# A scan kernel whose recurrence goes by 64 tokens instead of 128, with two chunks side by side on the partitions

## The chip, the cores and the metric

The kernel runs on the eight cores of one Trainium2 chip. Each core has TensorE (matrix products and transposes; PE in the profile, with its weight loads as PEld), VectorE (DVE), ScalarE (ACT) and GpSimd (POOL), an SBUF of 128 partitions, and PSUM banks into which TensorE writes. SyncE (SP) starts the transfers. The eight cores work on one image each and exchange nothing. The metric is the device time of the slowest core in microseconds (us).

## The reference, cut to what matters

Layer 0 is a selective state-space layer of the Mamba-2 kind over the 4096 tokens (64x64 pixels) of an image with 384 channels. After a group norm and an input projection to 1580 columns (z, x, B, C, dt), a 3x3 depthwise convolution with silu gives x, B and C, and the recurrence runs over 12 heads of 64 channels with a state of 16:

```python
A_cumsum = jnp.cumsum(A, axis=-1)                   # within a chunk
L = jnp.exp(segsum(A))                              # decay from token s to token l >= s
Y_diag = jnp.einsum('bclhn,bcshn,bhcls,bcshp->bclhp', Cm, Bm, L, X)
decay_states = jnp.exp(A_cumsum[:, :, :, -1:] - A_cumsum)
states = jnp.einsum('bclhn,bhcl,bclhp->bchpn', Bm, decay_states, X)
...
state_decay_out = jnp.exp(A_cumsum)
Y_off = jnp.einsum('bclhn,bchpn,bhcl->bclhp', Cm, states, state_decay_out)
Y = (Y_diag + Y_off).reshape(b, seqlen, h, p)
...
y = y + x_inner * D_param[None, None, :, None]
y = (y - mu) * jax.lax.rsqrt(var + 1e-05) * gamma + beta
y = y * jax.nn.silu(z)
y = y @ W_out
```

Here X is x times dt and A is dt times a negative number per head. The chunk length changes only how the sum is split between Y_diag (inside a chunk) and Y_off (through the state that enters the chunk): any length gives the same Y. Layer 1 (a group norm and box sums over width and channels) follows; the change doesn't touch it.

## The kernel before

A core holds its image in SBUF. After the group norm the scan goes over eight tiles of 512 tokens (eight image rows), and each tile over four blocks of 128 tokens. In block s the kernel finishes the recurrence of 128 tokens, and beside it does a share of the work of other tiles: the input projection of the next tile (two of six channel chunks in blocks 0 and 1, the B/C projection in block 2), the z projection (even blocks), the output projection (odd blocks), and the convolution of the next tile on VectorE. Matrix products in fp32r take one pass; fp32 products take two, and show as two instructions.

Every engine has a written order of its own: `slot(t, u, i)` is written once per engine and walked over all blocks, and semaphores link the engines. Nothing reorders at run time, so an engine that waits holds back all that stands behind it.

On **TensorE** a block is (lines of the profile): transposes of x (L726) and of B (L727), the product of C and B (L731); three decay products for four heads each (L753, 512 columns, two parts each, into two PSUM buffers `ring[0]` and `ring[1]`), with a projection between the second and third; `middle()`, a z or output projection (L582, L595); transposes of the scaled C (L761) into `ring[1]`; transposes of the last block's y (L604); perhaps another input projection (L541); then the sum of y in PSUM: `direct` (L699, x times D), `of_state` (L704, the state's share Y_off, through `state_diag`, in which the state stands spread over heads), and 12 `mixed` products (L711, one head each, Y_diag) with `late` projections between; at last the state product (L791), which gives what the block adds to the state.

On **ScalarE** (all through a helper, L872): the exponential of the decay sums into `mix`, `y_norm`, the copy of C (`cs`), `spread_state` (three copies into `state_diag`), silu of z (`gate`), `y_scale` (`y_affine`), `x_high` (the high part of x for the projection, `x_hi`), and evictions of projections.

On **VectorE**: `bc_m` (C times B, masked, L1322), `bc_scaled` (B and C with decays, L1323), `x_dt` (L1326); convolution steps (L1164, `conv_part`), `mix` times `bc_m` (L1338), more convolution steps; `gained` (the state product masked, L1349) and the state's update (L1353); the statistics of y (L1361 to L1369).

On **GpSimd**: `mask_decays`, six affine selects in a block that spread `a` over 128 tokens below the diagonal for the decay products (L451), `ln_root` (L422, L424), `gate_rows` (gate times y, L432) and in odd blocks `xz_low` (L437).

The decay mask writes one of two buffers:

```python
a = src[:, n * HG:(n + 1) * HG]
e.affine_select(a_tri[:, n % 2, part].rearrange("p (h l) -> p h l", h=HG),
                a.unsqueeze(2).to_broadcast([P, HG, P]), pattern=[[0, HG], [1, P]], base=0,
                channel_multiplier=-1, compare_op=ALU.is_ge, fill=0.0).then_inc(a_tri_ready, 1)
```

Of the kernel before, what the change touches and what calls it, by code (L numbers as in the profile page):

```python
# [49 lines left out]
NG = HEADS // HG  # L50
Q = 32
# [53 lines left out]
CONSTS = ["w_dt", "neg_a", "dt_bias", "ident", "after", "w_xbc", "w_bc", "w_conv", "b_conv", "upto", "ones"]  # L105
# [19 lines left out]
def build(nc, A):  # L125
    with ExitStack() as ctx:
# [22 lines left out]
        gained = sb("gained", SG, SJ, P)  # L149
# [4 lines left out]
        upto = sb("upto", P, P)  # L154
        ident = sb("ident", P, P)
# [16 lines left out]
        e_all = sb("e_all", SG, NSUB, SJ)  # L172
# [21 lines left out]
        a_tri = sb("a_tri", P, 2, 2, HG * P, dtype=F32R)  # L194
        mix = sb("mix", P, NG, HG * P)
        mix_flat = mix[:].rearrange("p j n -> p (j n)")
        after, ones = mix_flat[:, 0:P], mix_flat[:, P:2 * P]
        groups_at = 2 * P + KC * GROUPS
        to_group = mix_flat[:, 2 * P:groups_at].rearrange("p (k g) -> p k g", k=KC)
        from_group = mix_flat[0:GROUPS, groups_at:groups_at + C]  # L200

        bc_m = sb("bc_m", P, P)
# [10 lines left out]
        e_total = y[0:SG, 0:NSUB * HEADS]  # L213
# [3 lines left out]
        state = sb("state", SG, SJ, P)  # L217
        state_diag = sb("state_diag", SG, SJ, HB)
# [139 lines left out]
        def _(e):  # L358
            for counted in out_stored:
# [3 lines left out]
                b_conv=b_conv[:], chan=chan[:], d_chan=d_chan[:], head_mask=head_mask[:], c_sel=c_sel[:], pair_mask=pair_mask[:], dt_bias=dt_bias[:], neg_a=neg_a[:], upto=upto[:],  # L363
# [37 lines left out]
        def _(e):  # L401
            for counted in (y_rstd, l1_out, rows_gated):
                e.sem_inc(counted, START)
# [22 lines left out]
            def gate_rows(sp, t, i):  # L426

                h = i // 2
                e.wait_ge(y_scaled, START + sp + 1)
                e.wait_ge(z_stored, START + (t * 2 + h) * Z_PARTS + 3)  # L430
                v = gate[:, h, :, (i % 2) * P:(i % 2 + 1) * P]
                e.tensor_tensor(v, v, y_affine[:], ALU.mult).then_inc(rows_gated, 1)  # L432

            def xz_low(n):

                e.wait_ge(xz_hi_ready, n + 1)
                e.tensor_tensor(xz_lo[:], xb[:, :, n * HALF:(n + 1) * HALF], xz_hi[:].bitcast(F32),  # L437
                                ALU.subtract).then_inc(xz_lo_ready, 1)

# [24 lines left out]
            for j in range(2):  # L464
                mask_decays(j)

            def slot(t, u, i, first=False, top=False, left=0):
# [4 lines left out]
                if s + 1 < NSUB:  # L472
                    for j in range(2):
                        mask_decays((s + 1) * NG + j)
# [1008 lines left out]
```

## Time and profile before

| | before |
|---|---|
| median of 3 runs | 906.0 us (904.47 to 906.15) |
| profiled execution | 905.44 us |
| its span on the slowest core (core 4) | 903.6 us |
| spans of the eight cores | 900.1 to 903.6 us |
| mean granted TensorE clock of the cores | 0.971 to 0.980 |
| scan, eight tiles: transposes of x, first to last | 97.9 to 730.2 us |

The profile is of one execution on the slowest core. The span runs from the first to the last instruction; the profiled execution's own time is 1.84 us longer. Busy times are shares of that span. In the timelines a row is a group of like instructions that follow one another: its start, the time from its start to its end, and, in brackets, for how long the engine was idle before it and whose instruction ended that.

### The profile page before, as it was taken

What the parts mean: (1) busy time and instruction counts of PE and PEld (TensorE: products, weight loads), DVE (VectorE), ACT (ScalarE), POOL (GpSimd) and SP (SyncE); (2) the same over time, 40 slices, a digit from 0 to 9 for tenths busy, and PEclk for the clock granted to TensorE, in tenths of its full rate; (3) what the DMA queues carried; (4) which work ended last, traced back from release to release, by engine and by line L of the source; (5) the groups of instructions that cost most, each with busy time, mean ns of one, the idle gap of its engine ahead of it and who ended that gap; (6) DMA issues with size and microseconds to landing.
All of it is one profiled execution on the core that took longest, in us unless ns stands there. A gap on an engine that the chain in (4) does not pass through costs nothing.

```text
span 903.6 us, 15169 instructions; the slowest of 8 cores (900.1 to 903.6 us)
## 1 busy us (share of the span) xinstructions
PE 825.6 (91%) x5726; PEld 703.5 (78%) x5726; DVE 718.4 (80%) x1118; ACT 555.7 (62%) x1086; POOL 384.2 (43%) x389
## 2 busy tenths in 40 slices
PE   0599699999999999999999999999998998699996
PEld 0255477888888888888888888888877877599995
DVE  5789489888989898988989898989885431389896
ACT  0362667657766768576677667685665552288885
POOL 2216534344445434544444454345434411055655
PEclk9999699999999999999999999999999998699998
DMA  8600000000000000000000000000000000011111
GB/s 274 205 1 1 0 2 1 1 19 1 18 18 1 19 1 18 2 18 1 18 1 18 18 1 19 1 19 1 19 1 18 18 2 22 17 45 62 54 54 70
DMA packets 17623, 24.42 MB, mean 27 GB/s; under 512 B 2800, under 2 KB 14096, under 8 KB 17168
## 3 DMA queue, kind: packets, MB, share of 16 engines
q1 hardware_dynamic: 17552, 23.46, 8.0%
q8 instruction: 46, 0.75, 0.4%
q14 instruction: 25, 0.20, 0.1%
HBM read 17.16 MB, written 6.29 MB: 26 GB/s over the span
## 4 chain that ended last, share of the span: by engine, by line
PE 67%; DVE 19%; ACT 4%; issue 4%; POOL 2%; DMA 2%; SPq 1%; DVEq 0%; POOLq 0%; ACTq 0%
PE proj L595 10%; PE proj L541 8%; PE proj L582 8%; DVE conv_out L1164 8%; PE y_sums L711 7%; PE turned L832 5%; PE y_sums L699 3%; PE y_sums L704 3%; PE ring L753 3%; PE ring L842 3%; PE y_sums L842 2%; DVE bc_acc L1196 2%; PE proj L528 2%; DMA xb<-in_x 2%; PE turned L604 2%
## 5 line engine op out<-in xcount | busy, mean ns | idle before, releaser
L1164 DVE SCALAR_TENSOR_TENSOR conv_out<-conv_in,w_conv,conv_out 128x512 f32<-128x512 f32 x336 | 287.9, 920 | 0.0
L451 POOL TENSOR_SCALAR_AFFINE_SELECT a_tri<-a_hi 128x512 fp32r<-128x512 f32 x96 | 76.0, 792 | 169.7 <-PE ring L753 169.7
L432 POOL TENSOR_TENSOR gate<-gate,y_affine 128x768 f32<-128x768 f32 x32 | 78.4, 2450 | 121.2 <-ACT y_affine L872 121.2
L595 PE MATMUL proj<-gate,w_out 128*128 128x256 f32 x540 | 127.2, 386 | 0.0
L595 PEld LDWEIGHTS proj<-gate,w_out 128*128 128x128 f32 x540 | 101.4, 192 | 13.4
L711 PEld LDWEIGHTS y_sums<-x_dt,mix 128*128 128x128 f32 x768 | 97.7, 191 | 14.1 <-DVE mix L1338 5.7
L711 PE MATMUL y_sums<-x_dt,mix 128*128 128x64 f32 x768 | 96.6, 269 | 2.0 <-DVE mix L1338 2.0
L872 ACT ACT_TABLE_LOAD x66 | 84.7, 1283 | 2.5 <-PEq L1475 1.3
L1349 DVE TENSOR_TENSOR gained<-ring,pair_mask 96x256 f32<-96x256 f32 x32 | 13.4, 418 | 89.1 <-PE ring L791 89.1
L872 ACT ACTIVATE gate<-proj 128x512 f32<-128x512 f32 x48 | 28.4, 592 | 86.1 <-PE proj L582 86.1
L451 POOL TENSOR_SCALAR_AFFINE_SELECT a_tri<-a_lo 128x512 fp32r<-128x512 f32 x96 | 80.3, 836 | 0.0
L872 ACT ACTIVATE mix<-ring 128x512 f32<-128x512 f32 x96 | 53.7, 592 | 31.7 <-PE ring L753 31.7
L872 ACT ACTIVATE y_affine<-turned,chan 128x128 f32<-128x128 f32 x192 | 70.2, 463 | 1.0 <-PE turned L604 1.0
L1338 DVE TENSOR_TENSOR mix<-mix,bc_m 128x512 f32<-128x512 f32 x96 | 65.7, 735 | 5.1 <-ACT mix L872 5.0
L753 PE MATMUL ring<-a_tri,after_r 128*128 128x512 f32 x192 | 59.3, 418 | 8.4 <-ACT mix L872 5.5
L437 POOL TENSOR_TENSOR xz_lo<-xb,xz_hi 128x768 fp32r<-128x768 f32 x15 | 32.8, 2184 | 79.5 <-ACT xz_hi L872 79.5
L872 ACT ACTIVATE cs<-ring 96x256 f32<-96x256 f32 x32 | 12.2, 381 | 71.3 <-PE ring L761 71.3
L582 PE MATMUL proj<-xz_hi,w_z_hi 128*128 128x256 f32 x288 | 54.1, 296 | 0.0
L832 PE MATMUL turned<-xres,conv_out 128*128 128x128 f32 x384 | 50.2, 282 | 0.4 <-ACT conv_out L872 0.4
L872 ACT ACTIVATE conv_out<-proj 128x384 f32<-128x384 f32 x86 | 36.3, 493 | 22.2 <-PE proj L823 22.2
L582 PE MATMUL proj<-xz_hi,w_z_lo 128*128 128x256 f32 x288 | 49.7, 281 | 0.0
L582 PE MATMUL proj<-xz_lo,w_z_hi 128*128 128x256 f32 x288 | 49.6, 280 | 0.0
(175 smaller groups left out, 1844.7 us busy)
## 6 DMA issues: line engine op xcount, KB each, us to landing
xb<-in_x SPq DMA_DIRECT2D x8, 768.0 KB, 12.3
xres<-in_x SPq DMA_DIRECT2D x16, 384.0 KB, 3.5
out<-gate SPq DMA_DIRECT2D x32, 192.0 KB, 1.9
gate<-in_w_xbc SPq DMA_DIRECT2D x1, 1152.0 KB, 10.1
conv_out<-in_w_z SPq DMA_DIRECT2D x1, 1152.0 KB, 8.5
w_out<-in_w_out SPq DMA_DIRECT2D x1, 1152.0 KB, 12.3
xres<-in_band_c SPq DMA_DIRECT2D x1, 220.5 KB, 2.9
mix<-in_to_group SPq DMA_DIRECT2D x2, 48.0 KB, 8.1
```

Source lines behind the costliest of these rows:

```text
L432: e.tensor_tensor(v, v, y_affine[:], ALU.mult).then_inc(rows_gated, 1)
L451: e.affine_select(a_tri[:, n % 2, part].rearrange("p (h l) -> p h l", h=HG), a.unsqueeze(2).to_broadcast([P, HG, P]), pattern=[[0, HG], [1 ...
L541: mm = e.matmul(proj_of(tile, c)[:], w[:, k, c * P:(c + 1) * P], x[:, k], start=(n == 0 and k == 0), stop=(n == len(parts) - 1 and k == KC ...
L582: mm = e.matmul(proj[1][:, c * HALF:(c + 1) * HALF], w[:, k, (2 * q + c) * P:(2 * q + c + 1) * P], x[:, k], start=(n == 0 and k == 0), sto ...
L595: mm = e.matmul(proj[1][:, n * HALF:(n + 1) * HALF], w_out[:, k, m * P:(m + 1) * P], gate[:, h, k], start=(k == 0), stop=(k == ZC - 1))
L711: return e.matmul(y_sums[:, h // (HEADS // 2), at:at + HD], mix[:, h // HG, (h % HG) * P:(h % HG + 1) * P], x_dt[:, i % 2, h * HD:(h + 1) ...
L753: mm = e.matmul(ring[j % 2], after_r[:], a_tri[:, (s * NG + j) % 2, part], start=(part == 0), stop=(part == 1))
L832: mm = e.matmul(turned[:, n, k * P:(k + 1) * P], src[:, i % 2, k * P:(k + 1) * P], band, start=True, stop=True)
L842: mm = e.matmul(l1_sums(i)[:, n, BAND_LO[k]:BAND_HI[k]], src[:, i % 2, k * P:(k + 1) * P], band_c[:, k, 0:BAND_HI[k] - BAND_LO[k]], start= ...
L872: return e.activation(out, in_, func, **kw)
L1164: e.scalar_tensor_tensor(out=acc, in0=conv_in[:, c, dy:ROWS + dy, dx:dx + W], scalar=w_conv[:, c, tap:tap + 1], in1=acc, op0=ALU.mult, op1 ...
L1338: e.tensor_tensor(v, v, bc_m[:].unsqueeze(1).to_broadcast([P, HG, P]), ALU.mult).then_inc(mix_ready, 1)
```

## The change

A block of 128 tokens becomes two chunks of 64. The first lies on partitions 0 to 63, the second on 64 to 127. A head's products inside a chunk are then 64x64, and TensorE takes them in opposite corners of its array (`tile_position`).

- Decays: `after` and `upto` are cut to the chunk, so the sums for all 12 heads are 128x768: four products of 384 columns (L734) in place of six of 512. GpSimd builds `a_tri` with two products of 768 elements against the mask `upto_rel` (L441) in place of six selects. `mix` has two buffers (even and odd blocks), and ScalarE fills it in one step.
- Y_diag: 24 `mixed` products of 64x64 in the corners (0,0) and (64,64) (L697) in place of 12 of 128x128. C times B (L720) is two such products.
- Y_off: `of_state` (L688) has one product per chunk and half, in two column groups, and stands behind `late(1)`. It now needs the state in the middle of this block, so `spread_state` copies both chunks' states (three copies of 512 elements) and stands behind `y_scale` and `x_high` on ScalarE.
- State: 12 products (L753), in two row groups and three column groups, stand behind the C transposes, which go to `turned` instead of `ring[1]`. VectorE makes `gained` for both chunks (L1343) and moves the state twice in a block, from `state[:,0]` to `state[:,1]` (L1348) and back (L1362).
- `gate_rows` (L1176) and `xz_low` (L1181) move from GpSimd to VectorE. `y_norm` stands ahead of the first taps, and y's transposes wait for this block's `cs`. In the setup the decay totals are made per chunk.

TensorE, block 2 of a tile, from `direct` to the block's end, before (`proj` is the late z projection, `y_sums` the sum of y, `ring` the state product):

```order
L699 MATMUL y_sums<-d_diag,conv_out 128x128 x6
L704 MATMUL y_sums<-state_diag,cs 128x384 x2
L711 MATMUL y_sums<-x_dt,mix 128x64 x4
L582 MATMUL proj<-xz_hi,w_z_hi 128x256 x3
L582 MATMUL proj<-xz_lo,w_z_hi 128x256 x3
L582 MATMUL proj<-xz_hi,w_z_lo 128x256 x3
L711 MATMUL y_sums<-x_dt,mix 128x64 x4
L582 MATMUL proj<-xz_hi,w_z_hi 128x256 x3
L582 MATMUL proj<-xz_lo,w_z_hi 128x256 x3
L582 MATMUL proj<-xz_hi,w_z_lo 128x256 x3
L711 MATMUL y_sums<-x_dt,mix 128x64 x4
L791 MATMUL ring<-x_dt,bc_scaled 32x128 x6
```

The same place after, from the state product, which now stands ahead of the transposes of y:

```order
L753 MATMUL ring<-x_dt,bc_scaled 32x128 x12
L586 MATMUL turned<-ident,y 128x128 x6
L681 MATMUL y_sums<-d_diag,conv_out 128x128 x6
L697 MATMUL y_sums<-x_dt,mix 64x64 x8
L564 MATMUL proj<-xz_hi,w_z_hi 128x256 x3
L564 MATMUL proj<-xz_lo,w_z_hi 128x256 x3
L564 MATMUL proj<-xz_hi,w_z_lo 128x256 x3
L697 MATMUL y_sums<-x_dt,mix 64x64 x8
L564 MATMUL proj<-xz_hi,w_z_hi 128x256 x3
L564 MATMUL proj<-xz_lo,w_z_hi 128x256 x3
L564 MATMUL proj<-xz_hi,w_z_lo 128x256 x3
L688 MATMUL y_sums<-state_diag,cs 64x384 x4
```

Eight more `mixed` products (L697) end the block. The state product has left the block's end, and `of_state` stands where it needs a state that VectorE and ScalarE make in this block.

VectorE, block 2, from `bc_m` to the statistics of y, before:

```order
L1322 TENSOR_TENSOR bc_m<-turned,upto 128x128
L1323 TENSOR_TENSOR bc_scaled<-turned,to_from 128x384
L1326 TENSOR_TENSOR x_dt<-turned,dt 128x768
L1164 SCALAR_TENSOR_TENSOR conv_out<-conv_in,w_conv,conv_out 128x512 x6
L1338 TENSOR_TENSOR mix<-mix,bc_m 128x512 x3
L1164 SCALAR_TENSOR_TENSOR conv_out<-conv_in,w_conv,conv_out 128x512 x5
L1129 TENSOR_TENSOR x_lo<-xb,x_hi 128x1536
L1349 TENSOR_TENSOR gained<-ring,pair_mask 96x256
L1353 SCALAR_TENSOR_TENSOR state<-state,e_all,gained 96x128 x2
L1164 SCALAR_TENSOR_TENSOR conv_out<-conv_in,w_conv,conv_out 128x512 x3
```

After:

```order
L1327 TENSOR_TENSOR bc_m<-turned,upto_rel 128x64
L1328 TENSOR_TENSOR bc_scaled<-turned,to_from 128x384
L1331 TENSOR_TENSOR x_dt<-turned,dt 128x768
L1153 SCALAR_TENSOR_TENSOR conv_out<-conv_in,w_conv,conv_out 128x512 x6
L1340 TENSOR_TENSOR mix<-mix,bc_m 128x768
L1343 TENSOR_TENSOR gained<-ring,pair_mask 96x512
L1348 SCALAR_TENSOR_TENSOR state<-state,e_all,gained 96x128 x2
L1153 SCALAR_TENSOR_TENSOR conv_out<-conv_in,w_conv,conv_out 128x512 x5
L1118 TENSOR_TENSOR x_lo<-xb,x_hi 128x1536
L1362 SCALAR_TENSOR_TENSOR state<-state,e_all,gained 96x128 x2
L1176 TENSOR_TENSOR gate<-gate,y_affine 128x6x128
L1153 SCALAR_TENSOR_TENSOR conv_out<-conv_in,w_conv,conv_out 128x512 x3
```

`gained` and the first state update have moved ahead of five convolution steps, a second update has come, and `gate_rows` (L1176) stands here instead of on GpSimd.

ScalarE, block 2, from the decays to the second silu of z, before:

```order
L872 ACTIVATE mix<-ring 128x512 x2
L872 ACTIVATE bc_in<-proj 128x4x64
L872 ACTIVATE mix<-ring 128x512
L872 ACTIVATE y<-y_sums,ln_rs 128x768
L872 ACTIVATE cs<-ring 96x256
L872 ACTIVATE state_diag<-state 32x2x128 x3
L872 ACT_TABLE_LOAD
L872 ACTIVATE table_probe<-minus_half 128x1
L872 ACTIVATE gate<-proj 128x512
L872 ACTIVATE y_affine<-turned,chan 128x128 x6
L872 ACTIVATE x_hi<-xb 128x1536
L872 ACTIVATE gate<-proj 128x512
```

After:

```order
L859 ACTIVATE mix<-ring 128x768
L859 ACTIVATE y<-y_sums,ln_rs 128x768
L859 ACTIVATE bc_in<-proj 128x4x64
L859 ACTIVATE cs<-turned 96x256
L859 ACT_TABLE_LOAD
L859 ACTIVATE table_probe<-minus_half 128x1
L859 ACTIVATE gate<-proj 128x512
L859 ACTIVATE y_affine<-turned,chan 128x128 x6
L859 ACTIVATE x_hi<-xb 128x1536
L859 ACTIVATE state_diag<-state 32x4x128 x3
L859 ACTIVATE gate<-proj 128x512
```

`spread_state` (`state_diag`) has moved behind a silu, six `y_affine` and `x_hi`.

The core of the diff:

```diff
-                    a = src[:, n * HG:(n + 1) * HG]
-                    e.affine_select(a_tri[:, n % 2, part].rearrange("p (h l) -> p h l", h=HG),
...
+                    a = src[:, n * HEADS:(n + 1) * HEADS]
+                    e.tensor_tensor(a_tri[:, part].rearrange("p (h l) -> p h l", h=HEADS),
+                                    a.unsqueeze(2).to_broadcast([P, HEADS, CK]),
+                                    upto_rel[:].unsqueeze(1).to_broadcast([P, HEADS, CK]), ALU.mult).then_inc(a_tri_ready, 1)
...
-                    return e.matmul(y_sums[:, j, 0:HB], cs[:, j], state_diag[:, j], start=False, stop=False, skip_group_check=True)
+                    for c in range(2):
+                        own = slice(c * CK, (c + 1) * CK)
+                        e.matmul(y_sums[own, j, 0:HB], cs[:, j, own], state_diag[:, c, j], start=False, stop=False,
+                                 tile_position=(0, c * CK), skip_group_check=True)
...
+                    for c in range(2):
+                        k = (h + c) % 2 * (HEADS // 2) + h // 2
+                        own = slice(c * CK, (c + 1) * CK)
+                        at = (k % (HEADS // 2)) * HD
+                        mm = e.matmul(y_sums[own, k // (HEADS // 2), at:at + HD], mix[own, s % 2, k * CK:(k + 1) * CK],
+                                      x_dt[own, i % 2, k * HD:(k + 1) * HD], start=False,
+                                      stop=(h >= HEADS - 2), tile_position=(c * CK, c * CK), skip_group_check=True)
...
+                e.wait_ge(state_gain, s)
+                e.wait_ge(a_tri_ready, s * 2 + 2)
+                for n in range(2):
                     for part in range(2):
+                        mm = e.matmul(ring[n][:, 0:HB], after_r[:], a_tri[:, part, n * HB:(n + 1) * HB], start=(part == 0),
...
+                            mm = e.matmul(ring[c][g * Q:(g + 1) * Q, j * P:(j + 1) * P], bc_scaled[own, 0, pair * Q:(pair + 1) * Q],
+                                          x_dt[own, i % 2, pair * P:(pair + 1) * P], start=True, stop=True,
+                                          tile_position=(c * CK, g * Q), skip_group_check=True)
...
             def spread_state(s):
-                e.wait_ge(state_added, START + s)
+                e.wait_ge(state_added, START + 2 * s + 1)
...
-                    a = act(state_diag[own, :, g * P:(g + 1) * P], state[own], ACT.Copy)
+                    a = act(state_diag[own, :, :, g * P:(g + 1) * P], state[own], ACT.Copy)
```

## Rows read from the trace of the kernel before

**Rows 1.** The page, busy us, share of the span and instructions of an engine

```profile
PE 825.6 (91%) x5726; PEld 703.5 (78%) x5726; DVE 718.4 (80%) x1118; ACT 555.7 (62%) x1086; POOL 384.2 (43%) x389
```

**Rows 2.** One middle tile: stretch, length, busy of PE, PEld, DVE, ACT, POOL, PEclk, DMA

```profile
432.62:515.34 82.72, 82.29 (x571) 70.43 (x571) 73.73 (x127) 56.01 (x109) 37.31 (x39) 1.00 0.04 11
```

**Rows 3.** Waits of all engines: us in total, times, longest us

```profile
DVE gained L1349 <- PE ring L791: 89.1, 24, 7.9
...
PE ring L753 <- ACT mix L872: 5.5, 3, 1.8
...
PEld ring L761 <- DVE x_dt L1326: 3.8, 6, 1.4
```

**Rows 4.** Waits of PE alone

```profile
PE ring L753 <- POOL a_tri L451: 1.9, 2, 1.0
```

**Rows 5.** Timeline of PE, block 0 of that tile: start us, us, line

```profile
429.62 0.42 PE L567 MATMUL ring<-bc,c_sel 32*32 32x128 f32 x8
429.97 0.88 PE L726 MATMUL turned<-ident,conv_out 128*128 128x128 f32 x6
...
434.55 0.62 PE L753 MATMUL ring<-a_tri,after_r 128*128 128x512 f32 x2
435.00 0.52 PE L582 MATMUL proj<-xz_hi,w_z_hi 128*128 128x256 f32 x3
...
437.14 0.38 PE L761 MATMUL ring<-ident,bc_scaled 128*96 128x128 f32 x2
...
441.46 1.46 PE L704 MATMUL y_sums<-state_diag,cs 96*128 96x384 f32 x4
442.75 1.00 PE L711 MATMUL y_sums<-x_dt,mix 128*128 128x64 f32 x8
...
447.60 0.64 PE L791 MATMUL ring<-x_dt,bc_scaled 128*32 128x128 f32 x12
448.17 0.88 PE L726 MATMUL turned<-ident,conv_out 128*128 128x128 f32 x6
```

**Rows 6.** Timeline of PE, block 2 of that tile

```profile
474.57 1.50 PE L558 MATMUL proj<-xb,w_bc 128*32 128x256 f32 x24
476.01 0.73 PE L753 MATMUL ring<-a_tri,after_r 128*128 128x512 f32 x2
...
482.69 1.10 PE L711 MATMUL y_sums<-x_dt,mix 128*128 128x64 f32 x8 [0.33 <-DVE mix L1338]
```

**Rows 7.** Timeline of DVE, blocks 0 and 2

```profile
424.64 2.37 DVE L1164 SCALAR_TENSOR_TENSOR conv_out<-conv_in,w_conv,conv_out 128x512 f32<-128x512 f32 x1
429.75 0.42 DVE L1349 TENSOR_TENSOR gained<-ring,pair_mask 96x256 f32<-96x256 f32 x1 [2.74 <-PE ring L791]
430.20 0.61 DVE L1353 SCALAR_TENSOR_TENSOR state<-state,e_all,gained 96x128 f32<-96x128 f32 x2
...
440.20 6.71 DVE L1164 SCALAR_TENSOR_TENSOR conv_out<-conv_in,w_conv,conv_out 128x512 f32<-128x512 f32 x10
...
476.85 5.18 DVE L1164 SCALAR_TENSOR_TENSOR conv_out<-conv_in,w_conv,conv_out 128x512 f32<-128x512 f32 x6
481.96 1.88 DVE L1338 TENSOR_TENSOR mix<-mix,bc_m 128x512 f32<-128x512 f32 x3
```

**Rows 8.** Timeline of POOL, the same stretches

```profile
424.65 1.81 POOL L432 TENSOR_TENSOR gate<-gate,y_affine 128x768 f32<-128x768 f32 x1 [1.15 <-ACT y_affine L872]
...
444.03 4.55 POOL L432 TENSOR_TENSOR gate<-gate,y_affine 128x768 f32<-128x768 f32 x1 [6.10 <-ACT y_affine L872]
```

**Rows 9.** The tile of rows 2, DVE's convolution steps (L1164) alone

```profile
432.62:515.34 82.72, 41.56 (x48) 1.00 0.04 11
```

**Rows 10.** Timeline of ACT, `spread_state` of block 0 and `x_high` of block 2

```profile
437.84 1.25 ACT L872 ACTIVATE state_diag<-state 32x256 f32<-32x256 f32 x3
...
484.59 1.52 ACT L872 ACTIVATE x_hi<-xb 128x1536 fp32r<-128x1536 f32 x1
```

More of the change, by code:

```diff
@@ L401, in _ @@
         def _(e):
-            for counted in (y_rstd, l1_out, rows_gated):
+            for counted in (y_rstd, l1_out):
                 e.sem_inc(counted, START)
@@ L472, in slot @@
                 if s + 1 < NSUB:
-                    for j in range(2):
-                        mask_decays((s + 1) * NG + j)
-                if i % 2 == 1 and s + 1 < NSUB:
-                    xz_low((s + 1) // 2)
-                if not first:
-                    gate_rows(s - 1, t if i else t - 1, (i - 1) % SUBS)
+                    mask_decays(s + 1)
             walk_scan(slot)
             ln_root(NSUB - 1)
-            gate_rows(NSUB - 1, TILES - 1, SUBS - 1)
             root(1)
@@ L730, in slot @@
                     e.wait_ge(c_stored, t + 1)
-                e.matmul(turned[:, 0, HB:HB + P], bc[rows, u], cz[rows], start=True, stop=True, tile_position=(i * Q, 0),
-                         skip_group_check=True).then_inc(x_transposed, 1)
+                for c in range(2):
+                    own = slice(c * CK, (c + 1) * CK)
+                    mm = e.matmul(turned[own, 0, HB:HB + CK], bc[rows, u, own], cz[rows, own], start=True, stop=True,
+                                  tile_position=(i * Q, c * CK), skip_group_check=True)
@@ L772, in slot @@
                     direct(c)
-                e.wait_ge(cs_stored, s + 1)
-                e.wait_ge(state_spread, s + 1)
-                for j in range(SJ):
-                    of_state(j)
+                e.wait_ge(mix_ready, s + 1)
                 for h in range(0, HG):
@@ L782, in slot @@
                 late(1)
+                e.wait_ge(cs_stored, s + 1)
+                e.wait_ge(state_spread, s + 1)
+                for j in range(SJ):
+                    of_state(j)
                 for h in range(2 * HG, HEADS):
@@ L1372, in _ @@
             end = TILES
+            gate_rows(NSUB - 1, end - 1, SUBS - 1)
             add_out(end - 1, 0, 1)
@@ L1458, in layout @@
         "dt_bias": np.tile(dt_bias, (P, 1)), "neg_a": np.tile(a_log, (P, 1)),
-        "upto": (k <= m).astype(f), "after": (k > m).astype(f), "ones": np.ones((P, P), f),
+        "upto": ((k <= m) & (k // CK == m // CK)).astype(f), "after": ((k > m) & (k // CK == m // CK)).astype(f),
+        "upto_rel": (k % CK <= m[:, 0:CK]).astype(f), "ones": np.stack([np.tile(k // CK == c, (1, SG)) for c in range(2)], 1).astype(f),
         "ident": np.eye(P, dtype=f), "to_group": by_partition(to_group, KC),
```

197 lines of the change are left out of this document (97 added, 100 removed).

## The prediction, made before the changed kernel ran

> **What bounds the kernel now.** I read the busy shares first: TensorE 91%, VectorE 80%, ScalarE 62%, GpSimd 43% [rows 1]. A share is a mean over stages, so next come the stretches. The scan is eight tiles; the middle tiles repeat every 82.72 us, and in one of them TensorE is busy for 82.29 us at the full granted clock (1.00, which is 2.4 GHz) and VectorE for 73.73 [rows 2]. The waits say the same from the other side: VectorE waits 89.1 us in all for the state product at the end of a block (24 times), TensorE for little: 5.5 us and 1.9 us for the decay products' buffers, and 3.8 us in six cases for x_dt, which the transposes of C need [rows 3, 4]. So TensorE's own work is the bound, with VectorE about 9 us behind per tile. Only in block 2 of a tile does TensorE already wait for VectorE's mix, 0.33 us [rows 6].
>
> I then price TensorE's passes by the distance of neighbouring starts in block 0 of a tile [rows 5]. (An fp32 matmul shows as two passes, an fp32r one as one.) Decay products of 512 columns: 434.55 to 435.00 for two, 0.225 each. Projections of 256 columns, fp32r: 435.00 to 437.14 for 18, 0.119 each. State products of 384 columns: 441.46 to 442.75 for four, 0.32 each, which is 0.107 per 128 columns. From 442.75 to 447.60 stand 24 mixed passes and 18 projection passes: 4.85 - 18 x 0.119 = 2.71, so 0.11 per mixed pass. A mixed pass streams only 64 columns and yet costs as much as 128: its 128-column weight load sets the time.
>
> **The change part by part, TensorE per block.** Decay products: six of 512 columns become four of 384: 6 x 0.225 = 1.35 against 4 x 0.17 = 0.68, so -0.67. Mixed: 24 passes with 128-column weights become 48 with 64-column weights in two opposite corners. No row shows two 64x64 corners; the nearest are the C moves, eight passes in four diagonal 32x32 corners in 0.35 (429.62 to 429.97) where one after another would be 8 x 0.107 = 0.86 [rows 5], and the B/C projection, 24 passes of 256 columns in four column groups in 1.44 (474.57 to 476.01) instead of 24 x 0.215 = 5.2 [rows 6]. Both run side by side nearly in full, so I take 24 rounds at half of 0.11: 1.34 against 2.67, -1.33 (bounds 0 and -1.33). State read-out (of_state): eight passes of 64 weight columns in two column groups, four rounds of 0.32, no change (bound +1.29 when one after the other). State product: 24 passes in six corners, four rounds of 0.107 as before with three (447.60 to 448.17 less the shape change); two row groups above one another are shown in no row, so 0 to +0.44, and I take 0, by the nearness to the column groups. C times B: two passes of 128 columns become two rounds of 64, -0.1.
>
> Against this stand changes of the array's shape. The 12 state-product passes take 0.57 up to the next transposes where four rounds need 0.43; the C moves 0.35 for 0.21; the B/C projection 1.44 for 1.29: 0.14 to 0.15 per change of shape. Before there are four in a block, afterwards twelve (the new ones: around both late projections, around the read-out, around the state product which now stands between the transposes of C and of y, and between B and C times B). Eight more at 0.15 is +1.2 (bounds 0.9 and 1.6). The Trainium skill's page "TensorEngine Tiling (Array Packing)", section Tiling Modes, speaks against the edit here: changing the tiling mode, not only the tile, drains the array. The 0.14 agrees; a sum without that rule would be -2.1 per block where the sum above is -0.9. Sum: -0.67 - 1.33 - 0.1 + 1.2 = **-0.9 per block**, -28.8 over 32 blocks.
>
> Waits taken away: the second and third decay product no longer share buffers with the first, so the 5.5 + 1.9 = 7.4 us [rows 3, 4] go. They lie in the blocks at the scan's end where no projection fills that place. At the very end gate_rows stands on VectorE, about 0.9 instead of GpSimd's 1.81 [rows 8]: -0.9.
>
> **VectorE per block.** Mix 1.88 to 0.9 (three of 512 [rows 7], now one of 768 elements at the same rate), the state's two updates 0.61 to 1.2 and gained +0.25, gate_rows +0.9, xz_low in every second block +0.45, bc_m -0.06: +1.1, so +4.4 per tile. This is covered by the 9 us of slack, and it is helped by GpSimd. The convolution step takes 0.67 undisturbed (ten in 6.71), but 48 of them are busy for 41.56 us in a tile instead of 32.2 [rows 7, 9]: 9.4 us go to the port. One step took 2.37 while gate_rows ran on GpSimd for 1.81, 1.7 lost; another time gate_rows itself took 4.55, waiting until the steps were over [rows 7, 8]. The Trainium skill's page "SBUF — State Buffer", section "SBUF: two separate sides", has this as an exclusive lock between a VectorE instruction with two SBUF inputs and a GpSimd one; the 2.37 and the 4.55 agree. Afterwards GpSimd has two products of 768 elements per block in place of selects, gate_rows and xz_low. I price one by gate_rows' shape, 1.81; each takes 0 (VectorE reads PSUM, or GpSimd waits) to 1.8 from VectorE. VectorE per tile: 73.7 - 9.4 + 4.4 = 68.7 plus 0 to 14.4, against TensorE's 82.3 - 3.6 = 78.7. In the middle (one of two) 76: TensorE stays the bound over a tile, not in each block.
>
> **What is late next.** In block 2 TensorE reaches the mixed products earlier: read-out -1.29, decays -0.67, but the state product (0.43 + 0.30) and one change (0.15) now ahead, so 482.36 becomes 481.3. The mix was ready at about 482.6 [rows 6, 7]; afterwards -1.0 (gained and state no longer ahead of the y statistics), 5.18 to 4.02 for the six steps if no product meets them, +0.3 for the whole mix instead of a third: 480.7 plus 0 to 3.3, with one product 482.4, a wait of 1.1. Further on, the read-out now needs this block's own state. ScalarE's spread stands behind x_high, which ended at 484.59 + 1.52 = 486.1; with the old spread (1.25) gone from ahead and the decays earlier, 484.2, then three copies of twice the width (1.25 to 2.5, I take 2.0): 486.2. TensorE would be there 0.9 + 2.14 + 0.6 after 481.3, at 484.9. Either wait holds block 2 back by some 1.3, less the 0.33 of before: +1.0 (0 to 2.4) [rows 6, 7, 10]. In block 3 the nine short B/C convolution steps stand ahead of x_dt, and both products can fall among them; TensorE's wait for x_dt, 0.6 today (3.8 in six), grows by 0 (products beside reads of PSUM) to 3.6 (both in full); I take two thirds of one product, +1.2. Together +2.2 per tile, from 0 to some 4.5 (three quarters of both upper ends). In blocks 0 and 1 the second input projection covers mix and spread; without that cover they would cost about 1 each.
>
> **Sum**, against the profiled execution of 905.44 (span 903.6 and 1.84 around it; 0.56 under the median of 906.0). Seven tiles: 7 x (3.6 - 2.2) = 9.8. Last tile: 3.6. Waits 7.4, end 0.9. In all -21.7: span 881.9, 883.7 with the rest, **884** at the median.
>
> **Rivals.** (a) Nothing is given back: products fall beside PSUM work and the spread is in time. Then 21.7 + 15.4 + some 3 for the waits that TensorE has today: 866. For it: 9 us of slack. Against: block 2 has no slack already. Chance 0.15. (b) Each product holds VectorE up in full, as the gate_rows at 424.65 did [rows 7, 8]: 73.7 - 9.4 + 4.4 + 14.4 = 83.1 per tile without a single wait, two to three more with part of today's: +2.5 x 7 - 11.9 = +5 to -5, about 905. For it: the 2.37. Against: the 4.55, and that one product begins while VectorE reads PSUM. Chance 0.12. The section on the two sides of SBUF named above gives the same outcome if GpSimd always takes the port first. (c) Slower: the passes of different corners run one after the other. Mixed +1.33, read-out +1.29, state product +0.44: +2.16 instead of -0.9 per block; no give-back then; 32 x 2.16 - 8.3 = +61, 967. It decides once more than about 38% of the 3.06 us between the two are lost (0.9 + 8.3/32 = 1.16 against 3.06). Against: the four-corner rows. For: they show 32-wide groups only, with many passes to one weight shape. Chance 0.13. (d) Corners overlap, but row groups of the state product don't, or shape changes cost 0.2: +0.4 per block, 897. Chance 0.08.
>
> **How the numbers follow.** Forecast 0.52, 884; its own range is 869 to 900, by a give-back of 0 to 4.5 instead of 2.2 in seven tiles (15.4 less, 16.1 more). With (a), (d) and half of (b) the range is 863 to 907; (c) stays out. About 0.2% (1.8 us) is what a measurement can tell from no change. Faster 0.77, same 0.06 (half of b), slower 0.17 (c and the rest of b).
>
> **What would show it.** Right: two mixed starts in one round and eight passes with their change in about 0.6; four 384-column decay passes in 0.7; distances of 0.14 at shape changes; a middle tile near 81.3 us; TensorE's waits for mix, state_diag and x_dt in blocks 2 and 3 alone; convolution steps near 32 us plus 4 to 8 in a tile; no wait for the decay buffers in the last tile. Wrong: mixed passes 0.05 apart without partners, a tile bound by VectorE, a_tri products well over 1.8 undisturbed, or a lower granted clock.

## The result, and the profile after

The changed kernel takes **872.92 us** at the median, against 906.02 for the kernel before; the ratio is 0.9638 with a 95% interval of 0.9619 to 0.9656. The forecast was 884 with a range of 863 to 907: the direction held, and so did the mechanism in the main (TensorE's work per block fell as forecast); the gain is 33 us where 22 were forecast. The profiled execution's span is 871.2 us (core 5) against 903.6.

The busy shares (page, part 1; the line that answers to [rows 1]):

```profile
PE 792.1 (91%) x7008; PEld 644.0 (74%) x7008; DVE 721.2 (83%) x1167; ACT 551.1 (63%) x1023; POOL 222.9 (26%) x214
```

TensorE does 33.5 us less work in 1282 more instructions; GpSimd has lost 161 us of its 384. The middle tile of [rows 2] is now (all engines; the columns are those of [rows 2]):

```profile
419.66:499.90 80.24, 78.83 (x735) 63.46 (x731) 73.17 (x132) 55.42 (x101) 16.11 (x16) 1.00 0.04 11
```

and VectorE's convolution steps alone (the line that answers to [rows 9]):

```profile
419.66:499.90 80.24, 35.38 (x48) 1.00 0.04 11
```

80.24 us stand against 82.72. TensorE's busy time fell by 3.46, but it now idles for 1.41 in the tile. The 48 convolution steps take 35.38 instead of 41.56, so the shared port costs them 3.2 us above 32.2, not 9.4.

TensorE's waits (us in total, times, longest; these answer to [rows 3, 4]):

```profile
PE y_sums L697 <- DVE mix L1340: 6.7, 7, 1.1
...
PE y_sums L688 <- ACT state_diag L859: 3.5, 8, 1.4
...
PE turned L745 <- DVE x_dt L1331: 1.8, 7, 0.7
```

The waits for the decay buffers (5.5 and 1.9) are gone. The wait for `mix`, now 6.7 and once in each tile but the last, was small before:

```profile
PE y_sums L711 <- DVE mix L1338: 2.0, 6, 0.3
```

TensorE's timeline, block 0 of that tile (it answers to [rows 5]):

```profile
421.42 0.97 PE L734 MATMUL ring<-a_tri,after_r 128*128 128x384 f32 x4
422.23 0.86 PE L523 MATMUL proj<-x_hi,w_xbc_hi 128*128 128x512 f32 x3
...
426.74 0.65 PE L753 MATMUL ring<-x_dt,bc_scaled 64*32 64x128 f32 x24
427.32 0.87 PE L586 MATMUL turned<-ident,y 128*128 128x128 f32 x6
...
431.57 0.68 PE L697 MATMUL y_sums<-x_dt,mix 64*64 64x64 f32 x16
432.18 0.62 PE L564 MATMUL proj<-xz_hi,w_z_hi 128*128 128x256 f32 x3
...
433.45 0.68 PE L697 MATMUL y_sums<-x_dt,mix 64*64 64x64 f32 x16
...
435.31 1.51 PE L688 MATMUL y_sums<-state_diag,cs 96*64 96x384 f32 x8
436.75 0.68 PE L697 MATMUL y_sums<-x_dt,mix 64*64 64x64 f32 x16
437.37 0.87 PE L713 MATMUL turned<-ident,conv_out 128*128 128x128 f32 x6
```

Read by distances of neighbouring starts: the decay products take 0.81 with their change of shape (1.05 and 0.45 before, where a projection stood between them). A group of 16 mixed passes takes 0.61 where eight took 0.81 (442.75 to 443.56 before). In the single records of the group two passes start 0.007 us apart and the next two 0.058 us later: the corners run side by side. The 24 passes of the state product take 0.58, as the 12 did (0.57), so its row groups run side by side too. The read-out takes 1.44 instead of 1.29, one change of shape more. And late projections of nine passes now last 1.27 (432.18 to 433.45) instead of 1.15, also by the change.

TensorE, block 2 and the C transposes of block 3:

```profile
470.34 0.68 PE L697 MATMUL y_sums<-x_dt,mix 64*64 64x64 f32 x16 [0.94 <-DVE mix L1340]
...
474.47 1.51 PE L688 MATMUL y_sums<-state_diag,cs 96*64 96x384 f32 x8 [0.31 <-ACT state_diag L859]
...
488.46 0.42 PE L745 MATMUL turned<-ident,bc_scaled 128*96 128x128 f32 x2 [0.15 <-DVE x_dt L1331]
```

Block 2 gives back 0.94 + 0.31 where 0.33 stood before. The length of a block is the distance of the first transposes of x from those of the next block (in block 0: 420.01 to 437.37 after, 429.97 to 448.17 before). It repeats within 0.04 us over the middle tiles of a run, so effects far below a run's scatter can be read from it. In e1, e2, e10 and e12 some cores ran at a lower clock in every run, so these four are told by cores at the full clock and without a median. A middle tile of each kernel, in us:

| kernel | block 0 | block 1 | block 2 | block 3 | tile |
|---|---|---|---|---|---|
| before | 18.20 | 23.82 | 16.22 | 24.47 | 82.72 |
| after | 17.35 | 22.98 | 16.18 | 23.73 | 80.24 |
| e1 heads one after another | 18.17 | 23.84 | 16.62 | 24.19 | 82.82 |
| e2 late projections first | 16.81 | 22.49 | 16.17 | 23.20 | 78.67 |
| e3 masks later | 17.35 | 22.98 | 16.17 | 23.34 | 79.84 |
| e4 spread first | 17.35 | 22.98 | 15.80 | 24.37 | 80.50 |
| e5 both of these | 17.35 | 22.98 | 14.90 | 23.53 | 78.76 |
| e6 combination | 16.81 | 22.49 | 14.89 | 22.78 | 76.97 |
| e8 gate_rows on GpSimd | 17.35 | 22.98 | 16.17 | 24.43 | 80.93 |
| e10 one bank | 17.35 | 22.98 | 16.17 | 23.75 | 80.24 |
| e12 read-out last | 16.67 | 22.33 | 14.28 | 22.65 | 75.93 |

By stretches of the two traces the span's 32.4 us come from: the first tile 3.7, five middle tiles 12.4, the last two tiles 14.5, the stretch from the scan's last product to layer 1's group norm 2.2; start and layer 1 together take 0.4 back.

### The profile page after: what moved, and what is told of

Its sections match the earlier page's. It is cut to its first block, busy times and chain, and to the rows that moved or that the text cites. A ratio compares the mean times of both kernels' runs of the same rounds, so it can differ in the third digit from the quotient of the medians.

```text
span 871.2 us, 17504 instructions; the slowest of 8 cores (868.5 to 871.2 us)
## 1 busy us (share of the span) xinstructions
PE 792.1 (91%) x7008; PEld 644.0 (74%) x7008; DVE 721.2 (83%) x1167; ACT 551.1 (63%) x1023; POOL 222.9 (26%) x214
## 4 chain that ended last, share of the span: by engine, by line
PE 65%; DVE 25%; issue 3%; ACT 2%; DMA 2%; POOL 1%; SPq 1%; DVEq 0%; POOLq 0%; ACTq 0%
PE proj L577 10%; DVE conv_out L1153 9%; PE proj L523 8%; PE proj L564 7%; PE turned L819 5%; PE y_sums L697 5%; DVE bc_acc L1199 4%; PE y_sums L688 4%; PE y_sums L681 4%; PE ring L829 3%; PE y_sums L829 2%; PE turned L586 2%; DMA xb<-in_x 2%; PE proj L510 2%; DVE ln_st L1372 2%
## 5 line engine op out<-in xcount | busy, mean ns | idle before, releaser
L1153 DVE SCALAR_TENSOR_TENSOR conv_out<-conv_in,w_conv,conv_out 128x512 f32<-128x512 f32 x336 | 250.5, 808 | 7.7 <-ACT conv_out L859 7.7
L697 PEld LDWEIGHTS y_sums<-x_dt,mix 64*64 64x64 f32 x1536 | 52.2, 134 | 37.3 <-issue 24.1
L697 PE MATMUL y_sums<-x_dt,mix 64*64 64x64 f32 x1536 | 65.2, 224 | 6.7 <-DVE mix L1340 6.7
L859 ACT ACTIVATE state_diag<-state 32x512 f32<-32x512 f32 x96 | 60.1, 626 | 3.4 <-DVE state L1348 2.6
L1372 DVE BATCH_NORM_STATS2 ln_st<-y_sums 128x6 f32<-128x384 f32 x64 | 32.8, 553 | 30.0 <-PE y_sums L697 30.0
L441 POOL TENSOR_TENSOR a_tri<-a_lo,upto_rel 128x768 fp32r<-128x768 f32 x32 | 54.6, 1707 | 0.0
L441 POOL TENSOR_TENSOR a_tri<-a_hi,upto_rel 128x768 fp32r<-128x768 f32 x32 | 48.3, 1510 | 19.3 <-PE ring L734 19.3
L688 PE MATMUL y_sums<-state_diag,cs 96*64 96x384 f32 x256 | 48.4, 498 | 3.5 <-ACT state_diag L859 3.5
L681 PEld LDWEIGHTS y_sums<-d_diag,conv_out 128*128 128x128 f32 x384 | 46.9, 192 | 1.8
L681 PE MATMUL y_sums<-d_diag,conv_out 128*128 128x128 f32 x384 | 48.0, 275 | 0.0
```

The lines of the kernel that those rows point to most:

```text
L441: e.tensor_tensor(a_tri[:, part].rearrange("p (h l) -> p h l", h=HEADS), a.unsqueeze(2).to_broadcast([P, HEADS, CK]), upto_rel[:].unsqueez ...
L681: return e.matmul(y_sums[:, c // KC, (c % KC) * P:(c % KC + 1) * P], conv_out[:, u, c, tok], d_diag[:, c], start=(c % KC == 0), stop=False ...
L688: e.matmul(y_sums[own, j, 0:HB], cs[:, j, own], state_diag[:, c, j], start=False, stop=False, tile_position=(0, c * CK), skip_group_check= ...
L697: mm = e.matmul(y_sums[own, k // (HEADS // 2), at:at + HD], mix[own, s % 2, k * CK:(k + 1) * CK], x_dt[own, i % 2, k * HD:(k + 1) * HD], s ...
L859: return e.activation(out, in_, func, **kw)
L1153: e.scalar_tensor_tensor(out=acc, in0=conv_in[:, c, dy:ROWS + dy, dx:dx + W], scalar=w_conv[:, c, tap:tap + 1], in1=acc, op0=ALU.mult, op1 ...
```

## The experiments

**e1: is it the corners?** The heads of the first chunk, then those of the second.

```diff
-                for h in range(0, HG):
-                    mixed(h)
+                for c in range(2):
+                    for h in range(0, HG):
+                        mixed(c, h)
```

> Edit of the changed kernel: in each group of mixed products the heads of the first chunk come one after another, then those of the second, so that neighbours stand in the same corner of the array. My theory (the two corners run side by side, and this carries the gain): in the changed kernel's trace two passes start together and the next two 0.058 us later; one after another that is 24 rounds of 0.058 = 1.4 us more in each of 32 blocks, 45 us, so about 915, and a group of 16 passes takes about 1.07 instead of 0.61. Rival (the gain is from the halved weight loads alone, corners don't overlap): no change, 873, and the group stays at 0.61.

Core 2 (clock 0.98) had a span of 889.0, 20 above the changed kernel's cores (868.5 to 871.2). Block 0 is longer by 0.82 and block 1 by 0.86. So corners do run side by side, and the gain of blocks 0 and 1 hangs on it: with less of it they are no better than before. But 1.4 a block was expected. TensorE's timeline of e1, block 0:

```profile
438.89 0.96 PE L696 MATMUL y_sums<-x_dt,mix 64*64 64x64 f32 x16
439.78 0.62 PE L564 MATMUL proj<-xz_hi,w_z_hi 128*128 128x256 f32 x3
```

**e2: what does a change of shape cost?**

```diff
-                e.wait_ge(mix_ready, s + 1)
-                for h in range(0, HG):
-                    mixed(h)
                 late(0)
-                for h in range(HG, 2 * HG):
-                    mixed(h)
                 late(1)
+                e.wait_ge(mix_ready, s + 1)
+                for h in range(0, 2 * HG):
+                    mixed(h)
```

> Edit of the changed kernel: both late projections stand ahead of the mixed products, so the last part of a block has four changes of the array's shape instead of seven; nothing else is changed. My theory (a change of shape costs 0.15 to 0.2 us of TensorE): 0.45 to 0.6 less in blocks 0, 1 and 3, and nothing in block 2, where the read-out waits for the spread state that ScalarE has at 474.35 in that tile whatever TensorE did before. 24 x 0.45 to 0.6 = 11 to 15 us less: 858 to 862. Rival 1 (a change of shape is free, the distances at it are modelled ends): 873. Rival 2 (VectorE is the bound after all): 873, with TensorE's waits for mix or x_dt grown by what was saved.

Blocks 0, 1 and 3 lose 0.54, 0.49 and 0.53, block 2 nothing. Three changes are 0.5, so one is **0.17 us**, as the theory had it, and rivals 1 and 2 are out. The spans of cores 4 to 7 are 861.2 to 861.7 against a median of 869.6 for the same four in the changed kernel, 8 less where 11 to 15 were expected: the first tile gained nothing (its block 2 is 17.13 instead of 16.18). In block 2 nothing is won because the read-out meets the state that ScalarE spreads. TensorE's timeline of e2, block 2 (core 5):

```profile
465.76 1.15 PE L697 MATMUL y_sums<-x_dt,mix 64*64 64x64 f32 x32
468.71 1.51 PE L688 MATMUL y_sums<-state_diag,cs 96*64 96x384 f32 x8 [1.81 <-ACT state_diag L857]
```

No wait for `mix` is left, and 1.81 of `state_diag` stands in its place.

**e3, e4, e5: what holds block 2?** Two causes stand one behind the other there. GpSimd's timeline of the changed kernel:

```profile
462.83 1.47 POOL L441 TENSOR_TENSOR a_tri<-a_hi,upto_rel 128x768 fp32r<-128x768 f32 x1
464.26 1.96 POOL L441 TENSOR_TENSOR a_tri<-a_lo,upto_rel 128x768 fp32r<-128x768 f32 x1
```

Meanwhile VectorE runs the six steps that stand ahead of `mix`:

```profile
464.14 5.27 DVE L1153 SCALAR_TENSOR_TENSOR conv_out<-conv_in,w_conv,conv_out 128x512 f32<-128x512 f32 x6
469.34 0.95 DVE L1340 TENSOR_TENSOR mix<-mix,bc_m 128x768 f32<-128x768 f32 x1
```

and ScalarE brings the spread behind x_high:

```profile
471.05 1.52 ACT L859 ACTIVATE x_hi<-xb 128x1536 fp32r<-128x1536 f32 x1
472.43 1.90 ACT L859 ACTIVATE state_diag<-state 32x512 f32<-32x512 f32 x3
```

e3 keeps the products off the steps; e4 moves the spread; e5 does both.

```diff
 # e3, in mask_decays
                 e.wait_ge(decay_summed, START + n)
+                e.wait_ge(mix_ready, n)
 # e4, in ScalarE's slot
+                spread_state(s)
                 if i == 2 and left > 1:
                     x_high(t + 2)
-                spread_state(s)
```

> Edit of the changed kernel: GpSimd's two mask products wait until VectorE has made this block's mix, so that they no longer meet the convolution steps ahead of it. My theory: the 0.94 us that TensorE waits for mix in block 2 go (the six convolution steps take about 4.0 instead of 5.27), but the read-out behind it waits for the spread state, which ScalarE has no sooner, so block 2 stays at 16.18 us and the time at 872 to 873; the wait for state_diag grows from 0.31 to about 1.25. Rival (the products' collision is what block 2 gives back): 0.94 x 7 = 6.6 less, 866.

> Edit of the changed kernel: on ScalarE the spread of the state stands ahead of x_high in block 2 instead of behind it. My theory: only the 0.31 us wait for state_diag goes in block 2, the 0.94 for mix stays: 0.31 x 7 = 2 us less, 871. Rival 1 (the spread is what holds block 2): 1.25 x 7 = 8.8 less, 864. Rival 2 (x_high comes 1.9 later, and VectorE's x_low waits for it and is late in block 3): 873 to 878.

> Edit of the changed kernel: GpSimd's mask products wait for this block's mix, and on ScalarE the spread stands ahead of x_high, together. My theory (block 2 of a tile gives back 1.25 us, 0.94 for mix and 0.31 for the spread state; each of the two hides behind the other, so only both edits together free it): block 2 from 16.18 to about 14.9, block 3 at 23.4 to 23.8 by VectorE's chain (which gains 1.2 in the B/C convolution and has to be 1.25 earlier), a middle tile of 78.7 to 79.1 instead of 80.24, spans 7 x 1.3 = 9 less, 861 to 863. Rival (the two edits add what each gave alone, -0.4 and +0.26 per tile): 80.1 per tile, 872.

e3: 870.37 median, 1.6 below the theory's 872 to 873, and block 2 stays at 16.17, as the theory had it. TensorE's wait moved (waits of PE, e3, core 2):

```profile
PE y_sums L689 <- ACT state_diag L860: 10.3, 8, 1.4
```

It was 3.5 in eight. `mix` is not waited for any more; the six steps take 4.06. Block 3 is shorter by 0.39, since the eight B/C steps ahead of its x_dt take 3.06 instead of 5.39 and the wait for x_dt goes; over seven tiles that is 2.7, which the theory had left out.

e4: 874.21. Block 2 loses 0.38, as expected, and block 3 grows by 0.64. Rival 2 gave the time, and its reason accounts for the smaller part: x_low waits 0.18 for x_high, and against the block's y statistics it and x_dt come 0.26 later, which is the 0.26 by which the tile is longer. The other 0.38 is what TensorE wins in block 2 and waits for in block 3 (5.9 us for x_dt instead of 1.8), as VectorE's chain ends its x_dt no sooner.

e5: **862.38** (ratio 0.9525, interval 0.9509 to 0.9541), inside the 861 to 863 of the theory, with 14.90 in block 2. Alone the edits change a tile by -0.40 and +0.26, together by -1.48. Each wait hid the other.

**e6 and e12: a faster version.** e6 takes e2 and e5 together and puts the B/C convolution behind x_dt; e12 also puts the read-out behind all mixed products.

```diff
 # e6, beside the edits of e2 and e5
-    [[(BCP, 0, TAPS)], [(2, 10, 13)], [(2, 13, TPP)], []],
+    [[], [(BCP, 0, TAPS)], [(2, 10, TPP)], []],
 # e12, beside those of e6
-                for h in range(0, 2 * HG):
+                for h in range(0, HEADS):
                     mixed(h)
...
                 for j in range(SJ):
-                    of_state(j)
-                for h in range(2 * HG, HEADS):
-                    mm = mixed(h)
+                    mm = of_state(j)
```

> Edit of the changed kernel, for a faster version: late projections ahead of the mixed products, mask products after mix, the spread ahead of x_high, and the B/C convolution of block 3 behind x_dt instead of ahead of it. My theory (the costs are separate: 0.5 of shape changes in every block, 1.25 in block 2, 0.4 in block 3): blocks of 16.8, 22.5, 14.6 to 15.0 and 22.8, a middle tile of 76.7 to 77.1, 845 to 848 in all. Rival (VectorE, busy for 73.2 us in a tile, becomes the bound): a tile of 78 to 78.7, no faster than with the late projections alone, 857 to 864, and TensorE waits for mix or x_dt in several blocks.

> Edit of e6, for a faster version: the read-out of the state stands behind all 24 mixed products at the block's end. My theory: one change of shape less (0.15 to 0.2 in each block, 5 to 6 us), and the 0.57 that TensorE still waits for the spread state in block 2 go (4 us): 850.2 - 10 = 840, blocks of 16.65, 22.3, 14.2 and 22.6. Rival (VectorE sets block 2 and 3 by now, busy for some 73 us in a tile of 77): the gain stays under 5 us, and TensorE waits for x_dt or mix.

> The kernel of e12 once more, for a clean time. In e12 the two cores that showed the full clock had spans of 838.8 and 839.4 against 845.3 to 847.5 of e6, and a middle tile of 75.93 against 76.97. Theory (that is the version's own time; the slower runs of e12 were disturbed): 841 to 844, ratio to the kernel before 0.929 to 0.933. Rival (the version itself makes dies slower): 850 or more again, with low clocks.

e6 takes 850.2 us (ratio 0.939, interval 0.9376 to 0.9404) and its blocks came as expected; the time is 2.2 above the 845 to 848 of the theory, in which the spans of the profiled execution lie (845.3 to 847.5). e13, the kernel of e12 again, takes **842.57** (ratio 0.9317, interval 0.9298 to 0.9336): the fastest version here, 7% under the kernel before and 3.5% under the changed one. Blocks 0, 1 and 3 lose 0.14, 0.16 and 0.13 for one change of shape less, block 2 loses 0.61. TensorE's timeline of e12, block 2 (core 3), without a wait:

```profile
451.85 1.61 PE L699 MATMUL y_sums<-x_dt,mix 64*64 64x64 f32 x48
453.52 1.51 PE L689 MATMUL y_sums<-state_diag,cs 96*64 96x384 f32 x8
```

**e7, e9: the waits at the scan's end.** On the kernel before, in the blocks without an input projection.

```diff
 # e7, on TensorE
                         elif chunks:
                             in_proj(t + off, chunks[0])
+                        else:
+                            middle()
                         e.wait_ge(decay_exps_ready, s * NG + 1)
...
-                middle()
+                if chunks:
+                    middle()
 # e9, also, on ScalarE
+                    elif j == 1:
+                        y_norm(s - 1)
-                if not first:
+                if chunks and not first:
                     y_norm(s - 1)
```

> Edit of the kernel before: in the blocks without an input projection (the last five) the first z or output projection stands between the second and the third decay product instead of behind the third. My theory (part of the gain is the waits of the last five blocks, and in one of them the clock falls after the wait): the 5.5 and 1.9 us of waits go, and so does the fall of the granted clock to 0.75 over the output projection of that block, 1.7 more: 906 - 9.1 = 897. Rival (the mix comes later by this and the wait moves to the mixed products): 906. If the waits go and the clock falls all the same: 898.6.

> Edit of the kernel before: as in e7 (the z or output projection ahead of the third decay product in the last five blocks), and in those blocks ScalarE does y_norm behind the second exponential instead of the third. In e7 the waits of 7.4 us for the decay buffers became 7.3 us of waits of the transposes of y for y_norm, which stood behind the third exponential. My theory now (the waits at the scan's end hang on the order of three exponentials and y_norm on ScalarE, not on the buffers alone; the changed kernel has one exponential with y_norm right behind it): these 7.3 go too, and with them the fall of the clock in tile 6: 906 - 7.3 - 1.7 = 897. Rival (ScalarE or VectorE is late in these blocks anyway, and the wait moves on to mix): 904 to 906.

e7: 905.17 (ratio 1.0001, interval 0.999 to 1.0011): my theory fell. The waits for the decay buffers went, and so did the fall of the clock behind the longest of them, but in their place stands (waits of PE, e7):

```profile
PE turned L604 <- ACT y L875: 7.3, 7, 1.4
```

`y_norm` stands behind the third exponential on ScalarE, so what delays the third decay product delays y's transposes. e9 moves it, and the wait is gone: 902.43 us at the median, 3.6 of the 9 expected (its profiled execution is the fastest of four: 900.03, with a span of 898.2 against 903.6, of which 1.1 is the last projection). Part of the rest went into a wait elsewhere (TensorE, e9, core 4, block 3 of the seventh tile):

```profile
671.45 2.29 PE L595 MATMUL proj<-gate,w_out 128*128 128x256 f32 x6 [2.35 <-DVE xb L1210]
```

The output projection waits 2.35 for VectorE's residual sum, and behind that wait the granted clock is 0.72 from 671.41 to 677.40 where it had been 1.00.

**e8: is it gate_rows' place?** GpSimd does it again, behind the mask products.

```diff
 # GpSimd's slot
                     mask_decays(s + 1)
+                if not first:
+                    gate_rows(s - 1, t if i else t - 1, (i - 1) % SUBS)
 # VectorE's slot
-                if not first:
-                    gate_rows(s - 1, t if i else t - 1, (i - 1) % SUBS)
```

> Edit of the changed kernel: gate_rows stands on GpSimd again, behind the mask products, as in the kernel before. My theory (its place matters little in a middle tile): VectorE saves 0.94 a block and loses 0 to 1.7 where its convolution steps meet the product, within 0.5 per tile either way, and 0.9 is added at the scan's end: 871 to 877. Rival 1 (the move to VectorE carries part of the gain, by freeing the convolution steps): convolution steps from 35.4 to about 41 per tile, TensorE waits more in blocks 2 and 3, 1 to 2 per tile, 880 to 888. Rival 2 (VectorE's chain is what block 3 waits for): 1 less per tile, 866.

878.55 (ratio 0.9706, interval 0.969 to 0.9722), 1.6 above the theory's range. The convolution steps stay at 35.4 in a tile, so rival 1's mechanism is out. Block 3 alone is longer, by 0.70. VectorE's timeline of e8, block 2:

```profile
478.39 2.17 DVE L1365 SCALAR_TENSOR_TENSOR state<-state,e_all,gained 96x128 f32<-96x128 f32 x2
```

and GpSimd's:

```profile
473.21 7.20 POOL L442 TENSOR_TENSOR gate<-gate,y_affine 128x768 f32<-128x768 f32 x1 [5.04 <-ACT y_affine L870]
```

gate_rows waits through the steps and then meets the state's second update, which takes 2.17 instead of 0.60. VectorE saves 0.94 and loses 1.57; the 0.6 between them comes out as TensorE's longer wait for x_dt.

**e10: must the two corners write different banks?**

```diff
-                        k = (h + c) % 2 * (HEADS // 2) + h // 2
+                        k = h % 2 * (HEADS // 2) + h // 2
```

> Edit of the changed kernel: both corners of a pair of mixed products take the same head, so that they write the same PSUM bank (on different partitions) instead of two banks. My theory (the corners are what counts): no change, 872 to 874, 16 passes in 0.61. Rival (two corners run side by side only when they write different banks): the pairs come apart, by up to 0.46 for a group of 16, 1.4 a block, and then up to 45 us more.

No. The blocks are those of the changed kernel within 0.02, and cores 2 to 5 have spans of 869.1 to 870.0. The pairing over two banks brings nothing here.

Affine selects at the new size, in place of the mask products, were not tried.

## Why the prediction was right, and where it was not

**TensorE per block: right.** Forecast -0.9; blocks 0 and 1, which wait for nothing, measure -0.85 and -0.84. Each term stands in block 0's rows: the decays -0.69 (0.67 forecast), 24 rounds of 0.058 = 1.39 for the mixed passes (1.34), the state product 0.58 as before, and a change of shape at 0.15 to 0.17 (0.15). The nearest rows, 32-wide groups, did carry over to 64x64 corners; rival (c) is out by the trace and by e1, rival (d) by the 0.58 and by e2. The Trainium skill's page "TensorEngine Tiling (Array Packing)", section Tiling Modes, says that changing the mode drains the array; e2 and e12 put 0.17 and 0.15 on one change.

**Block 2's give-back: right in size, and its two causes held.** Forecast 1.0 above the old 0.33; measured 0.94 + 0.31 - 0.33 = 0.92. That "either wait holds block 2 back" is what e3, e4 and e5 show.

**Block 3's give-back: the step that failed.** "TensorE's wait for x_dt, 0.6 today ... I take two thirds of one product, +1.2." Both products do fall among the short B/C steps, and these take 5.39 instead of 4.20, the +1.2. The 0.6 was the wait of the weight loads (PEld); the products themselves came 0.26 late. And VectorE comes to these steps earlier. Before, in block 2 (VectorE):

```profile
483.76 4.97 DVE L1164 SCALAR_TENSOR_TENSOR conv_out<-conv_in,w_conv,conv_out 128x512 f32<-128x512 f32 x5
...
493.29 1.02 DVE L1361 BATCH_NORM_STATS2 ln_st<-y_sums 128x6 f32<-128x384 f32 x2
```

After, the same places:

```profile
471.45 3.39 DVE L1153 SCALAR_TENSOR_TENSOR conv_out<-conv_in,w_conv,conv_out 128x512 f32<-128x512 f32 x5
...
479.81 1.01 DVE L1372 BATCH_NORM_STATS2 ln_st<-y_sums 128x6 f32<-128x384 f32 x2
```

The statistics start 3.29 after TensorE's block start (476.52) instead of 5.08 (488.21), 1.8 earlier; 1.58 of it are the five steps, which no longer meet gate_rows (3.39 against 4.97). I had taken that out of VectorE's sum per tile, but not out of the chain that leads to block 3. The wait for x_dt grew by about 0.1 only: without it block 3 is 0.39 shorter (e3), and before it was 0.26 (the output projection ahead of the C transposes takes 5.44 there, 495.38 to 500.82, where 5.18 is usual). e8 puts gate_rows back, and 0.70 of the forecast 1.2 comes. So a middle tile is -3.5 of work + 0.9 in block 2 + 0.1 in block 3, the measured -2.5, instead of -3.6 + 2.2 = -1.4. Over the five middle tiles that is 5.4 of the 11 us that the sum fell short. Of the rest the first tile has 2.3 (3.7 against 1.4; its block 2 was 17.4 to 18.3 long before, and no run asks why), the last two tiles 2.1 and the scan's end 1.3; start and layer 1 take 0.4 back.

**The products' price: too high.** 1.47 undisturbed instead of 1.81, and per tile they cost the convolution steps 3.2 and the B/C steps 1.2 more than before, not 7.2. Where a product meets a run of steps, it can also be the one to wait: 7.20 for gate_rows in e8. Rival (b) is out.

**The waits at the end: right in sum, incomplete in cause.** 7.4 were forecast, from "no longer share buffers". They went, and the last two tiles brought 14.5 where 12.4 were forecast. But e7 shows that taking the waits for the buffers away by the order on TensorE alone gives nothing, and e9, which moves y_norm too, gains 3.6. That the changed kernel's single exponential, with y_norm right behind it, does the rest is argued and not shown.

**The clock: not in the sum.** In the last block of the seventh tile the kernel before lost more than the wait. Stretches of its trace on core 4 (the column before the last two is the granted clock):

```profile
660.80:667.60 6.80, 6.80 (x25) 5.67 (x24) 6.66 (x13) 1.48 (x2) 1.90 (x3) 0.75 0.00 0
...
736.77:741.95 5.18, 5.18 (x26) 4.49 (x25) 1.47 (x3) 1.48 (x2) 0.00 (x0) 1.00 0.01 2
...
760.98:768.02 7.04, 7.04 (x36) 6.84 (x36) 0.00 (x0) 0.00 (x0) 0.00 (x0) 0.59 0.00 0
```

The first is the output projection behind TensorE's longest wait for the decay buffers, 1.83 us. 24 passes take 6.86 up to the next start where 5.18 is usual: 1.7 lost, as the engine went between its levels of 2.4 and 1.2 GHz. In the changed kernel the wait and the fall are gone. But the fall doesn't follow from the wait's length: the second is the same projection in the eighth tile, after a wait of the same 1.83, at a clock of 1.00, and in the seventh tile core 3 kept 1.00 after 1.82 (5.18 for the projection, 660.91 to 666.09). The third is the last projection, after a wait of 4.17; afterwards it is, on core 5,

```profile
730.62:736.46 5.84, 5.84 (x36) 5.65 (x36) 0.87 (x2) 0.00 (x0) 0.00 (x0) 0.72 0.29 84
```

which is 1.2 shorter at a higher mean clock. So the scan's end brought 2.2 where 0.9 was forecast: the forecast 0.9 came (the projection starts 0.98 sooner after the scan's last product), and the 1.2 of the clock is luck. On core 0 of the changed kernel the clock fell to 0.58 and the projection took 7.07; in e9 it took 5.65 to 5.91 on cores 0 to 4 after the unchanged wait of 4.17. What sets the fall stays open.

## What to carry to other kernels

Add up a sum by chains, not by engines: a saving on an engine that is not the bound counts where its chain ends last, so follow it into the next block before charging a wait there. Two late arrivals one behind the other hide each other; remove both before judging either. Small products in corners pay when neighbours in the queue take different corners, and then the changes of shape, here at about 0.17 us each, are the next thing to group together.

## What the runs showed that was not expected

- TensorE takes up passes for a free corner while three for the other corner still stand ahead of them (e1: 439.175 against 439.345), so even a bad order lost 0.28 of 0.46 us per group.
- Two corners can write the same PSUM bank, on different partitions, at no cost (e10).
- A GpSimd product of 768 elements per partition took 1.47 alone and 7.20 when a run of VectorE's steps came first (e8). The Trainium skill's page "SBUF — State Buffer", section "SBUF: two separate sides", calls the shared port an exclusive lock; the 7.20 and the state update's 2.17 agree, one for each side.
- After a wait of 1.83 us in the seventh tile of the kernel before, the next projection ran at a granted clock of 0.75 and took 1.7 longer, which nearly doubled the wait's price. After the same wait in the eighth tile it ran at 1.00 and took its usual 5.18, so a wait can cost its length or nearly twice that.
